# Optical attention, 64 heads of 16 wavelengths: one exponential per wavelength instead of two, stacked numerators, the norm of a head's last numerators carried into the next head

## The diff under test

ScalarE does a wavelength in one instruction, of 8192 columns for an even wavelength and 7168 for an odd one, through a ring of two slots of a whole wavelength. VectorE still makes key tile 7 of the odd ones, one step earlier than before. TensorE's four column groups are now two query halves times two halves of the keys (before: two query halves times two wavelengths), and up to three wavelengths are stacked in one PSUM bank, by a window of the values that is shifted by nine rows for each. So a head has six fills of numerators to copy (before eight), and the transposes become products with a folding matrix that adds the two halves of the keys. Division is done three times a head instead of four; the last fill's fold, division and sum over the wavelengths are put behind the next head's first product. The tile work uses the second bank of `tr` for itself. The Newton iteration of the layer norms has three steps instead of four.

```diff
-NCH = 2 * W
 CK = KT // 2
-SLOTS = 4
+SLOTS = 2
+CHUNK = (KT * S, (KT - 1) * S)
+VR = D + 1
+STACK = 3
+VW = VC + (STACK - 1) * VR
+VAT = (STACK - 1) * VR
+FILLS = ((0, 1, 2), (3, 4, 5), (6, 7, 8), (9, 10, 11), (12, 13), (14, 15))
+NF = len(FILLS)
+FILL_OF = [f for f, ws in enumerate(FILLS) for _ in ws]
+GROUPED = [(f, f + 1) for f in range(0, NF, 2)]
...
+POWER_STEP = 2
...
-        ring = sb("ring", [P, SLOTS, CK * S])
-        vh = sb("vh", [P, 2, KT, VC])
+        ring = sb("ring", [P, SLOTS, KT * S])
+        vh = sb("vh", [P, 2, KT, VW])
...
-        vmant = ring[:, SLOTS - 1, (CK - 1) * S:CK * S]
-        vlast = sb("vlast", [P, 2, 2, VC])
+        vmant = ring[:, 1, CHUNK[1]:KT * S]
+        vlast = sb("vlast", [P, 2, 2, VW])
...
-        numer = sb("numer", [P, 2, HALF])
-        recip = sb("recip", [P, 32])
-        coef = sb("coef", [P, 32])
-        parts = sb("parts", [P, W // 2, 8, 2, D])
+        numer = sb("numer", [P, HALF])
+        recip = sb("recip", [P, 2 * KT, STACK])
+        coef = sb("coef", [P, 2 * KT, STACK])
+        parts = sb("parts", [P, 2 * KT, D, W // 2])
+        fold = sb("fold", [P, 2 * VC])
...
+            halves = ident[:, :].rearrange("p (qh kh r) -> p qh kh r", qh=2, kh=2)
+            nc.vector.tensor_tensor(fold[:, :].rearrange("p (qh r) -> p qh r", qh=2), halves[:, :, 0, :], halves[:, :, 1, :], ALU.add)
...
-            for _ in range(4):
+            for _ in range(3):
...
                 with act.Fori(first, last) as quad:
-                    for i in range(8):
-                        pair, half, w2 = i // 4, (i // 2) % 2, i % 2
-                        w, chunk = 4 * quad + 2 * pair + w2, NCH * n + 8 * quad + i
-                        if i in (0, 2):
-                            act.wait_ge(sc_free, USES * n + ROW_USE + 1 + CK * (half + 1))
-                        if half == 0:
-                            act.reg_load(scale[w2], scale_bits[:, bass.ds(w * H + n % H, 1)])
+                    for i in range(4):
+                        w, chunk = 4 * quad + i, W * n + 4 * quad + i
+                        if i == 0:
+                            act.wait_ge(sc_free, USES * (n + 1))
+                        act.reg_load(scale[i % 2], scale_bits[:, bass.ds(w * H + n % H, 1)])
                         act.wait_ge(slot_free, chunk + 1)
                         apart(act)
-                        cols = CK * S - (S if half == 1 and w2 == 1 else 0)
-                        nc.scalar.activation(ring[:, i % SLOTS, 0:cols],
-                                             scores[:, bass.ds(n % 2, 1), half * CK:(half + 1) * CK, :].rearrange("p o k s -> p (o k s)")[:, 0:cols],
-                                             ACT.Exp, scale=scale[w2]).then_inc(probs_ready, 1)
+                        nc.scalar.activation(ring[:, i % SLOTS, 0:CHUNK[i % 2]],
+                                             scores[:, bass.ds(n % 2, 1), :, :].rearrange("p o k s -> p (o k s)")[:, 0:CHUNK[i % 2]],
+                                             ACT.Exp, scale=scale[i % 2]).then_inc(probs_ready, 1)
...
+        def weigh_values(pe, n, buf, w):
+            f = FILL_OF[w]
+            j, pair, w2 = FILLS[f].index(w), w // 2, w % 2
+            first, final = j == 0, w == FILLS[f][-1]
+            window = slice(VAT - j * VR, VAT - j * VR + VC)
+            if w == 0:
                 pe.wait_ge(vh_ready, n + 1)
-            pe.wait_ge(probs_ready, NCH * n + 4 * pair + 2 * half + 2 + START)
+            pe.wait_ge(probs_ready, W * n + w + 1 + START)
             for k in range(CK):
                 for g in range(G):
-                    qh, w2 = g // 2, g % 2
-                    col = k * S + qh * HALF
-                    sums = pv[g * VC:(g + 1) * VC, pair % 2, :]
-                    if half == 1 and k == CK - 1 and w2 == 1:
-                        continue
-                    last = nc.tensor.matmul(sums, vh[:, buf, half * CK + k, :], ring[:, 2 * half + w2, col:col + HALF],
-                                            start=(half == 0 and k == 0), stop=(half == 1 and k == CK - 1))
-            if half == 1:
-                for j, (stream, step) in enumerate(((vpower, 2), (vprobs, VSTEPS))):
-                    pe.wait_ge(vexp_step, VSTEPS * (8 * n + pair) + step)
-                    for qh in range(2):
-                        g = 2 * qh + 1
-                        last = nc.tensor.matmul(pv[g * VC:(g + 1) * VC, pair % 2, :], vlast[:, buf, j, :],
-                                                stream[:, pair % 2, qh * HALF:(qh + 1) * HALF], start=False, stop=(j == 1))
-            last.then_inc(slot_free, 2)
-        def transpose_numer(pe, n, quad):
-            pe.wait_ge(tr_read, 4 * n + quad + START)
-            for pair in range(2):
-                pe.wait_ge(pv_read, 8 * n + 2 * quad + pair + 1)
-                for blk in range(4):
-                    last = nc.tensor.transpose(tr[:, pair, blk * P:(blk + 1) * P],
-                                               numer[:, pair, blk * P:(blk + 1) * P], ident[:, :])
+                    qh, kh = g // 2, g % 2
+                    kt = kh * CK + k
+                    sums, cols = pv[g * VC:(g + 1) * VC, f % 2, :], slice(qh * HALF, (qh + 1) * HALF)
+                    if kt == KT - 1 and w2 == 1:
+                        if qh == 0:
+                            pe.wait_ge(vexp_step, VSTEPS * (8 * n + pair) + POWER_STEP)
+                        nc.tensor.matmul(sums, vlast[:, buf, 0, window], vpower[:, pair % 2, cols], start=False, stop=final)
+                    else:
+                        last = nc.tensor.matmul(sums, vh[:, buf, kt, window], ring[:, w % SLOTS, kt * S + qh * HALF:kt * S + (qh + 1) * HALF],
+                                                start=(first and k == 0), stop=(final and k == CK - 1 and (kh == 1 or w2 == 0)))
+            if w2 == 1:
+                pe.wait_ge(vexp_step, VSTEPS * (8 * n + pair) + VSTEPS)
+                for qh in range(2):
+                    g = 2 * qh
+                    last = nc.tensor.matmul(pv[g * VC:(g + 1) * VC, f % 2, :], vlast[:, buf, 1, window],
+                                            vprobs[:, pair % 2, qh * HALF:(qh + 1) * HALF], start=False, stop=final)
+            last.then_inc(slot_free, 1)
...
+        def transpose_numer(pe, n, f):
+            if f % 2 == 0:
+                pe.wait_ge(tr_read, NF // 2 * n + f // 2 + START)
+            pe.wait_ge(pv_read, NF * n + f + 1)
+            for blk in range(4):
+                at = (f % 2) * 4 + blk
+                last = nc.tensor.matmul(tr[:, 0, at * 2 * VC:(at + 1) * 2 * VC], numer[:, blk * P:(blk + 1) * P],
+                                        fold[:, :], start=True, stop=True)
             last.then_inc(tr_full, 1)
...
+        def head_products(pe, n, tile_no=None, part=0, more=True, carried=True):
 
 
 
             buf = 1 if part == 2 else 0
-            for quad in range(4):
-                for wi in range(4):
-                    if wi == 0 and quad:
-                        pe.wait_ge(pv_read, 8 * n + 2 * quad - 1)
-                    weigh_values(pe, n, buf, 2 * quad + wi // 2, wi % 2)
-                    if wi == 0 and quad:
-                        if part == 1 and tile_no is not None and quad == 2:
-                            pe.wait_ge(tile_attT_made, tile_no + 1)
-                        if part == 1 and tile_no is not None and quad == 3:
-                            pe.wait_ge(tile_x1T_made, tile_no + 1)
-                        transpose_numer(pe, n, quad - 1)
-                    at = 4 * quad + wi
-                    if more:
-                        if at == 0 and tile_no is not None:
-                            max_tile(pe, n + 1, 0, (tile_hidden_copied, 4 * tile_no + 3) if part == 2 else None)
-                            max_tile(pe, n + 1, 1, (tile_hidden_copied, 4 * tile_no + 4) if part == 2 else (tile_added, tile_no + START))
-                        elif at < 4:
-                            max_tile(pe, n + 1, 2 * at)
-                            max_tile(pe, n + 1, 2 * at + 1)
-                        elif at == 4:
-                            broadcast_rowmax(pe, n + 1)
-                        elif 6 <= at < 10:
-                            shifted_tile(pe, n + 1, 2 * (at - 6))
-                            shifted_tile(pe, n + 1, 2 * (at - 6) + 1)
-                    if tile_no is not None and part == 1:
-                        if at == 5:
-                            tile_attention(pe, tile_no, n)
-                        elif at == 9:
-                            tile_projection(pe, tile_no, n)
-                        elif at == 11:
-                            tile_transpose(pe, tile_no)
-                        elif at == 13:
-                            tile_router(pe, tile_no, n)
-                        if at >= 12:
-                            tile_slice(pe, tile_no, n + 1, at - 12)
-                    if tile_no is not None and part == 2 and 10 <= at < 14:
```

(229 more changed lines are left out.)

12 lines of the change are left out of this document (removed).

## What the kernel has to compute

```python
cos_pm = jnp.cos(phase_modulators)               # [16 wavelengths, 16 heads]
def wl_step(acc, wl):
    cpm, iw = wl
    m = cpm[None, :, None, None]
    scores = jnp.einsum('bhqd,bhkd->bhqk', Q * m, K * m) * SCALE
    scores = scores * jnp.cos(KERR * scores * scores)
    attn = jax.nn.softmax(scores, axis=-1)
    return (acc + jnp.einsum('bhqk,bhkd->bhqd', attn, V) * iw, None)
acc, _ = jax.lax.scan(wl_step, zeros, (cos_pm, interference_weights))
x = _layernorm(x + proj_o(acc / 16))
x = _layernorm(x + experts(x))                   # 8 experts, top 2 of 9 gates
```

## Where the time went without the edit

| | before |
|---|---|
| time, median of 3 runs | 7164.55 us (7163.84 to 7164.82) |
| the profiled execution's own time, and its span | 7165.78 us, 7164.2 us |
| ScalarE busy | 6960.6 us (97%), of it the exponentials 6752.9 us in 2048 instructions |
| TensorE busy | 5953.2 us (83%) |
| VectorE busy | 5710.1 us (80%) |
| chain that ended last | ScalarE 56%, issue 25%, TensorE 10%, VectorE 2% |
| VectorE's seven instructions for key tile 7 of the odd wavelengths, x512 each | 382.1 + 355.6 + 355.4 + 355.4 + 622.6 + 627.2 + 627.2 us |
| VectorE's reciprocals of the sums, x256 | 90.7 us |
| VectorE's last sum over wavelengths, mean of one | 1951 ns |
| one instruction of a Newton step, mean | 159 ns |

### Profiler output for the unedited kernel

How to read it: one execution, slowest core, us unless ns; L and a number is a source line. 1 busy time by engine, 2 the same in 40 slices (tenths; PEclk the granted TensorE clock), 3 DMA queues, 4 the chain that set the end, 5 groups by cost and what they waited for, 6 DMA issues and landing times.

```text
span 7164.2 us, 125922 instructions
## 1 busy us (share of the span) xinstructions
PE 5953.2 (83%) x46020; PEld 2131.5 (30%) x46020; DVE 5710.1 (80%) x7952; ACT 6960.6 (97%) x2227; POOL 116.6 (2%) x244
## 2 busy tenths in 40 slices
PE   7877878887888888888888888888888888888877
PEld 2222222222323233233233233233232332332335
DVE  6777877777888888888888888888888888888873
ACT  6999999999999999999999999999999999999992
POOL 0000000000000000000000000000000000000000
PEclk8999999999999999999999999999999999999998
DMA  2000000000001001001000010010010010010001
GB/s 61 2 4 4 4 2 4 4 2 17 23 21 29 17 27 29 18 25 32 20 27 29 15 29 23 22 29 23 24 32 17 27 29 16 27 29 18 27 19 36
DMA packets 61133, 151.59 MB, mean 21 GB/s; under 512 B 10272, under 2 KB 28576, under 8 KB 60320
## 3 DMA queue, kind: packets, MB, share of 16 engines
q1 hardware_dynamic: 55648, 140.04, 6.8%
q10 hardware_dynamic: 4160, 2.10, 0.1%
q0 software_dynamic: 768, 1.57, 0.1%
HBM read 132.66 MB, written 11.01 MB: 20 GB/s over the span
## 4 chain that ended last, share of the span: by engine, by line
ACT 56%; issue 25%; PE 10%; ACTq 7%; DVE 2%; DMA 0%; SPq 0%; DVEq 0%
ACT ring L592 55%; PE pv L661 6%; ACTq L587 5%; ACTq L588 1%; DVE scores L797 1%; PE sc L1120 1%; PE pv L668 1%; PE tr L1128 1%; PE sc L644 1%; ACT L606 0%; ACTq L580 0%; PE sc L625 0%; DVE rowmax L787 0%; PE sc L278 0%; ACTq L157 0%
## 5 line engine op out<-in xcount | busy, mean ns | idle before, releaser
L592 ACT ACTIVATE ring<-scores 128x4096 f32<-128x4096 f32 (+3 forms) x2048 | 6752.9, 3391 | 27.1 <-DVE scores L797 20.4
L661 PE MATMUL pv<-ring,vh 128*32 128x512 f32 x30720 | 4022.8, 638 | 1130.3 <-ACT ring L592 1123.0
L661 PEld LDWEIGHTS pv<-ring,vh 128*32 128x32 f32 x30720 | 1009.1, 115 | 3809.5 <-issue 2109.5
L829 DVE COPY numer<-pv 128x512 f32<-128x512 f32 x512 | 352.4, 688 | 481.6 <-PE pv L668 477.2
L797 DVE COPY scores<-sc 128x1024 f32<-128x1024 f32 (+1 forms) x512 | 601.9, 1217 | 75.7 <-PE sc L644 72.7
L823 DVE SCALAR_TENSOR_TENSOR vprobs<-ring,vprobs 128x1024 f32<-128x1024 f32 x512 | 627.2, 1225 | 19.1 <-issue 1.5
L822 DVE SCALAR_TENSOR_TENSOR vprobs<-vprobs,vbits 128x1024 f32<-128x1024 f32 x512 | 627.2, 1225 | 17.5
L787 DVE TENSOR_REDUCE rowmax<-sc 128x1 f32<-128x1024 f32 x512 | 601.4, 1216 | 40.2 <-PE sc L625 39.0
L821 DVE SCALAR_TENSOR_TENSOR vprobs<-ring 128x1024 f32<-128x1024 f32 x512 | 622.6, 1216 | 2.9
L668 PE MATMUL pv<-vpower,vlast 128*32 128x512 f32 x2048 | 532.1, 595 | 0.0
L668 PE MATMUL pv<-vprobs,vlast 128*32 128x512 f32 x2048 | 529.6, 592 | 0.0
(11 more groups left out here) (157 smaller groups left out, 2655.8 us busy)
## 6 DMA issues: line engine op xcount, KB each, us to landing
tile_w<-in_L_ffn_w SPq DMA_DIRECT2D x192, 512.0 KB, 4.0
qt<-q_scratch SPq DMA_DIRECT2D x256, 36.0 KB
kt_<-k_scratch SPq DMA_DIRECT2D x256, 36.0 KB
ring<-in_L_ffn_w SPq DMA_DIRECT2D x2, 2048.0 KB, 12.6
ring<-in_L_attn_x ACTq DMA_DIRECT2D x4, 512.0 KB, 7.4
q_scratch<-ring SPq DMA_DIRECT2D x4, 512.0 KB, 4.8
k_scratch<-ring SPq DMA_DIRECT2D x4, 512.0 KB, 5.6
v_scratch<-ring SPq DMA_DIRECT2D x4, 512.0 KB, 5.2
```

What stands on the lines that cost most here:

```text
L592: nc.scalar.activation(ring[:, i % SLOTS, 0:cols], scores[:, bass.ds(n % 2, 1), half * CK:(half + 1) * CK, :].rearrange("p o k s -> p (o k ...
L661: last = nc.tensor.matmul(sums, vh[:, buf, half * CK + k, :], ring[:, 2 * half + w2, col:col + HALF], start=(half == 0 and k == 0), stop=( ...
```

## Timing with the edit

Run time went down by 1.2%.

The changed kernel takes 7078.11 us (median of 4 runs, 7077.56 to 7079.12) against 7164.19 us before (median of 4 runs, 7162.40 to 7164.82), a ratio of 0.988 (95% interval 0.9863 to 0.9898): 86 us faster.

What follows compares the result with a forecast made beforehand. The prediction took ScalarE's exponentials to bound the heads and summed 7164.5 - 80 (instructions) - 2 (Newton steps) + 5 (first wait), about 7087 us. It forecast 7086 us, 8 in 10 between 7066 and 7115 us.

Steps and rivals of the forecast that it cites:

- About 78 ns more for each instruction, 80 us: ScalarE's exponentials: each instruction pays about 78 ns beside its columns; removing 1024 of 2048, all on the path, saves about 80 us.
- Against it, about 5 us once, for the first exponential: Start of the heads: ScalarE's first exponential waits for eight copied key tiles instead of four, costing about 5 us once.
- Dropped Newton steps, about 2 us in the tail: Layer norms: the dropped Newton steps matter in the tail alone and save about 2 us.
- Handing over whole wavelengths keeps the overlap: Ring between ScalarE and TensorE: overlap stays, ScalarE working about 6 to 7 us on one slot while TensorE empties the other.
- The rival, that VectorE is too full in the steps that copy scores and holds up the slots: Score-copying steps: VectorE delays TensorE and ScalarE 2.5 us a head, losing 160 us, 7247 us; slower by over 0.2%: 0.08.
- Copies, divisions and transposes are off the path: VectorE's fewer numerator copies and divisions and TensorE's fewer transposes lighten engines off the path; no term in the sum.

## Afterwards

### Why the prediction was right, and which term was too small

**The main cause.** The kernel became 86 us faster (7164.2 to 7078.1 us) because ScalarE, which runs exponentials back to back, has 1024 instructions fewer and pays about 92 ns for each beside its columns. With the exponential of each wavelength cut in two again and everything else of the change kept, the kernel took 7164.3 us, the time of before (ratio 1.0001); cut in four it took 7351.9 us. Per added instruction, with the change in waits taken out, the first step cost 92 ns and the second 93 ns. The Trainium skill ("ScalarE: Activation LUTs", section "What ACT_TABLE_LOAD costs") gives 0.833 ns an element and 186 ns for one activation with immediate scale and bias, of which back-to-back activations overlap by about 93 ns; here the scale comes from a register. The runs agree: 0.834 ns a column, 92 to 93 ns an instruction left.

**"About 78 ns more for each instruction, 80 us": right mechanism, too small.** This is the term that was mis-sized. The saving of instructions is 94 us, 1024 times 92 ns, not 80. The prediction took the price of a column from the lengths of two forms, 2747 ns at 3072 columns and 3605 ns at 4096, which gives 0.838 ns, and stretched it over 3840 columns. The other forms fall on a flatter line: 1043 ns at 1024 columns and 1897 at 2048 (cut in four), 6168 at 7168 and 7022 at 8192 (the changed kernel), in both pairs 854 ns for 1024 columns, 0.834 ns a column. On that line 4096 columns take 3605 ns, as read, and 3072 take 2751, so the shorter form showed 4 ns less than the line. These 4 ns, spread over 1024 columns and multiplied by 3840, took 15 ns from the fixed cost. The times from start to start, 3295 ns at 3840 columns before and 6494 ns at 7676 after, give 0.834 ns at once. Lengths also hide an overlap: 6602 ns on average in the changed kernel, against 6494 ns from start to start.

**"Against it, about 5 us once, for the first exponential": right.** The first exponential starts at 80.5 us instead of 75.3; its wait on VectorE's copies of the scores is 26.9 us instead of 20.4.

**"Dropped Newton steps, about 2 us in the tail": right in size, read from the traces, not isolated.** The tail behind the last exponential is 173.9 us instead of 177.3 (172.8 and 173.1 in the kernels with the exponential cut in two and in four, whose tail is the same). In it each of the three instructions of a step runs 12 times instead of 16; at an estimated 200 ns each (162 ns busy and the idle time before the next), that is about 2.4 us.

**"Handing over whole wavelengths keeps the overlap": right, but the sum had no term for the waits that came with one exponential per wavelength.** ScalarE waits for TensorE 12.2 us instead of 5.1, and this 7 us is given back out of the 94. The waits come in 21 of the 24 pairs of heads that carry a tile, once in each. There ScalarE runs the Gelu of the experts between two loads of its function tables (ACT_TABLE_LOAD), TensorE runs dry, and its clock falls. The windows of the changed kernel over such a place (stretch: length, busy time of each engine and its instructions, granted TensorE clock, DMA share, GB/s), then its timeline:

```profile
2516.00:2523.00 7.00, 7.00 (x60) 2.75 (x60) 6.90 (x8) 6.96 (x5) 0.00 (x0) 1.00 0.01 4
2523.00:2530.15 7.15, 0.65 (x9) 0.01 (x1) 7.01 (x8) 7.14 (x3) 0.00 (x0) 0.65 0.00 0
2530.15:2533.00 2.85, 2.85 (x16) 0.78 (x20) 2.71 (x6) 2.85 (x1) 0.00 (x0) 0.50 0.00 0
```

```profile
2523.06 13.10 ACT L603 ACTIVATE ring<-scores 128x8192 f32<-128x8192 f32 x2
...
2530.15 6.20 PE L679 MATMUL pv<-ring,vh 128*32 128x512 f32 x32 [6.50 <-ACT ring L603]
...
2536.49 7.03 ACT L603 ACTIVATE ring<-scores 128x8192 f32<-128x8192 f32 x1 [0.33 <-PE pv L679]
```

TensorE idles 6.50 us for the next exponential, the granted clock goes from 1.00 through 0.65 to 0.50, which is the 1.2 GHz level, and the product of one wavelength takes 6.20 us. At the full clock of 2.4 GHz (granted clock 1.00 from 2160 to 2170 us) the same 32 products take 3.64 us, and in the first of the 24 places 5.24 us:

```profile
1886.95 5.24 PE L679 MATMUL pv<-ring,vh 128*32 128x512 f32 x32 [6.77 <-ACT ring L603]
...
2166.24 3.64 PE L679 MATMUL pv<-ring,vh 128*32 128x512 f32 x32
```

The slowed product is not done when the odd wavelength's exponential ends (2523.06 plus 13.10 is 2536.16), and the slot comes free 0.33 us late. The waits follow the length of this product: in the first three places it took 5.24, 5.59 and 5.95 us and ScalarE did not wait; in the next two it took 6.20 and 6.33 us, and the waits were 0.33 and 0.46 us. The hand-over of whole wavelengths is not to blame: with it kept and each exponential cut in two, the waits are 4.7 us in 11 places, as before the change (5.1 us in 11), and cut in four 2.1 us in 6. Why those kernels wait in fewer places was not looked into.

**The rival, that VectorE is too full in the steps that copy scores and holds up the slots: did not happen.** It was priced at 2.5 us a head, 160 us. All that ScalarE waited for TensorE is 12.2 us, and the waits lie behind the Gelus, so no more than that can come of it. TensorE and its weight loads (PEld) do wait for VectorE within the heads; the largest of these waits, and the largest on VectorE's own exponentials, are these (total us, times, longest):

```profile
PEld sc L636 <- DVE rowmax L797: 30.8, 29, 1.8
PEld pv L685 <- DVE vprobs L834: 14.1, 47, 0.3
PE sc L636 <- DVE rowmax L797: 5.3, 10, 0.8
PE sc L644 <- DVE rowmax L797: 4.1, 7, 1.3
```

**"Copies, divisions and transposes are off the path": right.** With all of them lightened and only the instruction count put back, the time was that of before (7164.3 us). With the last fill's fold, division and sum put back at the end of their own head, the kernel took 7079.0 us, 1 us from the changed kernel, although TensorE then waited 51.2 us for the numerators.

**How the sum came out.** The forecast of 7086 us missed by 8 us, and that it was no more is partly luck: it took 14 us too little for the instructions, and left out 7 us of waits that went the other way.

**What stays open.** The other parts (six fills, the fold, three divisions, the earlier exponentials of VectorE) were not undone one by one; shown is that all together they leave the time where it was when the instruction count is put back. With it put back, the stretch of exponentials is still 3.2 us shorter than before the change; that part of the gain has no cause shown. Whether these parts were needed for the whole-wavelength ring was not tried.

### What to carry to other kernels

Where an engine runs back to back and its columns stay, a change is worth the instructions that it takes from that engine, times the fixed cost that is left after neighbours overlap; take that cost from starts at two widths far apart, not from the lengths of two near ones. Work taken from engines that wait is worth next to nothing until the bound engine waits for them: here the time with the instructions put back was that of before. When the bound engine gets faster, look at the places where a partner has just idled: here TensorE's first product behind such a pause ran at the lower clock (6.20 us instead of 3.64), and it was what came late.

### What the runs showed of the hardware that was not expected

VectorE's last sum over the wavelengths, of 1024 elements a partition, takes 1220 ns instead of 1951 in the new layout, whose innermost axis is eight contiguous elements where it was two elements at a distance; no run shows which of the two counts. The multiplication that writes this layout got slower: 624 ns with 256 elements, where the old layout took 424 ns, and 865 ns with 384. Per head that is 1.22 + 0.62 + 2 x 0.87 = 3.6 us in place of 1.95 + 4 x 0.42 = 3.6 us: the layout pays on one side what it saves on the other.

In the first 16 heads, the exponentials of 8192 columns show 7049 ns, later ones 7022 ns; with the last fill's fold, division and sum put back in their own head it is 7016 and 7026. The starts do not move with it: within the first 16 heads, up to about 1874 us, they are 6494 ns apart in the changed kernel and 6493 ns with that work put back (980.50 us for 151 exponentials), both at about 7676 columns on average. So a length can change by about 30 ns at no cost. Why was not looked into.
